# Four graph layers on one core: a turned copy of x from memory, the attention product over 66 columns of v, and work moved between the vector, scalar and GpSimd engines

## The chip, the cores and the metric

One core of a Trainium2 chip runs the whole kernel. The core has TensorE (PE in the rows: matmuls, into eight accumulator banks of PSUM), VectorE (DVE), ScalarE (ACT), GpSimd (POOL) and SyncE (SP), which here only issues DMAs. Each engine takes its instructions in the order in which they were written and waits at semaphores. The metric is the device time of one execution in microseconds.

## The reference

64 independent elements, each with x of 128 x 384 and an adjacency matrix of 128 x 128, go through four layers. Each adds its result to x and normalises:

```
x = layernorm(x + L0(x, adj))    # attention, 12 heads of 32, masked by adj
x = layernorm(x + L1(x, adj))    # two inner layers: u_left, u_right, exp, mix, norm, relu
x = layernorm(x + L2(x, adj))    # two inner layers: softmax(h h^T) * adj, two triangles and a diagonal
x = layernorm(x + L3(x, adj))    # attention, 12 heads, -adj as bias, output projection
...
attn = delta / (jnp.sum(delta, axis=-1, keepdims=True) + 1e-10)      # L2
out  = softmax(scores) @ v, per head                                  # L0 and L3
```

All inputs and the output are float32. There are 19 weights of 384 x 384.

## The kernel before, in words

**Numbers in two halves.** A float32 value is kept as the sum of two float16 numbers, a high and a low half. A product of two such operands is three matmuls: high by high, high by low, low by high. The two halves of a weight (`w_hi`, `w_lo`) are made once, at the start. Three staging buffers take the weights from memory; ScalarE makes the high half of each (L826), VectorE the low half (L1075), and then the next weight may be loaded into the buffer. For x and for the attention's probabilities ScalarE makes the high half (`turn`, L855; `scores`, L876) and GpSimd the low half (L739, L750).

**Projections.** An element needs 19 projections. Each takes 9 matmuls of 384 columns (`project_natural`, L966 to L968, 11 of the 19) or 27 of 128 columns (`project_across`, L957 to L959, 8 of the 19). Their stationary or moving operand is x turned by 128 x 128 blocks. The turning is a DMA transpose from SBUF to SBUF, issued by SP: `turn` 0 for layer 0, 1 and 2 for layer 1, 3 and 4 for layer 2, 5 and 6 for layer 3. `turn` 0 needs x from memory, its two halves, and the transpose.

**Attention.** It runs in six groups of four heads (`scores` 0 to 2 in layer 0, 3 to 5 in layer 3). A group's probabilities are turned by a DMA transpose, and then `attend` multiplies them by v: for each head three matmuls of 33 columns (L1009 to L1011; 32 of v, and a column of ones that gives the row sum). So an element has 6 x 4 x 3 = 72 of them. ScalarE copies the 4 x 33 columns out of PSUM (L881), after which the bank may be used again (for groups 0, 1, 3 and 4; in groups 2 and 5 the bank takes later results first). `divide` (VectorE) then divides by the row sum.

**Small steps.** `minus_adj` (GpSimd, L778) makes -adj. `sums` (GpSimd, L783 and L785) makes the row scale of layer 2, twice for an element, between `delta_di` (VectorE, L1191) and the ScalarE instruction that applies it (L892).

**What sets the order.** Seven elements are under way at a time, each in its own buffers ("units"; the seventh, `last_unit`, takes the place of the staging buffers). A planner in the file goes through all steps of all 64 elements with a table of wanted times (`PARTS`, `SHIFTED`, `PERIOD`) and of costs, and writes each engine's list of steps; it also gives out the eight PSUM banks (`BANKS_AT`), and PE waits for the last reader of a bank (`READ_BY`, `bank_is_read`). SP's list holds the loads of x and adj (`load`), the transposes and the stores.

Of the kernel before, what the change touches and what calls it, by code (L numbers as in the profile page):

```python
# [9 lines left out]
ALU = mybir.AluOpType  # L10
# [39 lines left out]
def piece_of(row):  # L50
# [5 lines left out]
PERIOD = 22.1046  # L56

SHIFTED = {
# [30 lines left out]
}  # L89

ARRIVES = {("load", 0): 2.20, ("load", 1): 2.90, ("load", 2): 4.50, ("load", 3): 6.10, ("load", 4): 7.70, ("load", 5): 9.30, ("weight", 0): 6.60, ("weight", 1): 9.10, ("weight", 2): 11.60, ("beta", 0): 9.00}
# [6 lines left out]
    (SCALAR, "project", 6): (-1139.485, 0.370, 0.570, ((PE, "project", 6),), ()),  # L98
    (POOL, "low", 12): (-1064.435, 0.880, 1.120, ((SCALAR, "project", 12),), ()),
    (SCALAR, "project", 3): (-808.553, 0.387, 0.680, ((PE, "project", 3),), ()),  # L100
    (SCALAR, "turn", 5): (-805.152, 0.413, 0.600, ((SCALAR, "norm", 2),), ()),
    (SCALAR, "project", 16): (-788.183, 0.370, 0.570, ((PE, "project", 16),), ()),
    (VECTOR, "centre", 2): (-782.333, 0.525, 0.670, ((SCALAR, "inner_spread", 2),), ()),
    (SCALAR, "inner_spread", 3): (-721.090, 0.800, 0.920, ((VECTOR, "inner", 3),), ()),
    (SCALAR, "norm", 2): (-719.448, 0.598, 0.740, ((POOL, "residual", 2),), ()),
    (VECTOR, "u_gcn", 0): (-703.337, 0.680, 0.800, ((PE, "u_gcn", 0), (POOL, "sides", 0)), ()),
    (POOL, "bias", 8): (-684.003, 0.955, 1.090, ((SCALAR, "project", 8),), ()),
    (SCALAR, "u_di", 0): (-676.934, 0.342, 0.674, ((VECTOR, "u_di", 0),), ()),
    (SCALAR, "project", 15): (-632.329, 0.371, 0.570, ((PE, "project", 15),), ()),
    (SYNC, "turn", 3): (-624.273, 1.240, 3.600, ((POOL, "turn", 3),), ()),  # L110
    (POOL, "residual", 3): (-617.593, 1.050, 1.150, ((SCALAR, "spread", 3),), ()),
    (VECTOR, "add_bias", 0): (-617.157, 0.460, 0.720, ((PE, "project", 0),), ((SYNC, "store", 0),)),
    (SCALAR, "spread", 0): (-549.209, 0.830, 0.950, ((VECTOR, "residual", 0),), ()),
    (SCALAR, "turn", 3): (-542.795, 0.413, 0.600, ((SCALAR, "norm", 1),), ()),
    (POOL, "sums", 0): (-457.777, 0.870, 0.950, ((VECTOR, "delta_di", 0),), ()),
# [316 lines left out]
def sequence(engine):  # L432

    return ORDER[engine]
# [868 lines left out]
```

## Time and profile before

| | |
|---|---|
| time, median of 3 runs | 2648.01 us (2646.37 to 2648.55) |
| the profiled execution's own time | 2648.33 us |
| its span, first to last instruction | 2646.3 us |
| mean granted TensorE clock | 0.984 |
| PE busy | 95% of the span, 33856 matmuls |
| POOL, DVE, ACT busy | 84%, 80%, 78% |
| mean busy share of the DMA engines, 800 to 2440 us | 0.53 |

A matmul is shown from its start to its modelled end, and matmuls overlap, so their cost is read from start to start. "L957" is line 957 of the kernel. A wait is put down to the instruction that released it last.

### The profile page before, as it was taken

What the parts mean: (1) busy time and instruction counts of PE and PEld (TensorE: products, weight loads), DVE (VectorE), ACT (ScalarE), POOL (GpSimd) and SP (SyncE); (2) the same over time, 40 slices, a digit from 0 to 9 for tenths busy, and PEclk for the clock granted to TensorE, in tenths of its full rate; (3) what the DMA queues carried; (4) which work ended last, traced back from release to release, by engine and by line L of the source; (5) the groups of instructions that cost most, each with busy time, mean ns of one, the idle gap of its engine ahead of it and who ended that gap; (6) DMA issues with size and microseconds to landing.
All of it is one profiled execution on the core that took longest, in us unless ns stands there. A gap on an engine that the chain in (4) does not pass through costs nothing.

```text
span 2646.3 us, 91774 instructions
## 1 busy us (share of the span) xinstructions
PE 2513.5 (95%) x33856; PEld 1892.1 (71%) x33856; DVE 2112.3 (80%) x8230; ACT 2075.7 (78%) x5844; POOL 2230.9 (84%) x3340
## 2 busy tenths in 40 slices
PE   5799999999999999999999999999999999999985
PEld 4667677777777777777777777777777777777753
DVE  6687787877778888888888888888888888888874
ACT  6667877778778888888888788788788888888765
POOL 5488888888888898898888888888888888888874
PEclk9899999999999999999999999999999999999997
DMA  6834545545445555545545555554545555554533
GB/s 176 176 68 83 97 85 97 96 83 97 89 87 97 95 90 97 97 89 95 97 89 100 93 90 98 96 91 93 96 95 92 93 99 88 96 97 88 94 55 71
DMA packets 846822, 251.63 MB, mean 95 GB/s; under 512 B 805552, under 2 KB 845616, under 8 KB 846384
## 3 DMA queue, kind: packets, MB, share of 16 engines
q1 hardware_dynamic: 837920, 230.83, 50.3%
q10 hardware_dynamic: 8464, 14.94, 1.9%
q8 instruction: 277, 4.54, 0.7%
q14 instruction: 161, 1.32, 0.2%
HBM read 35.92 MB, written 12.58 MB: 18 GB/s over the span
## 4 chain that ended last, share of the span: by engine, by line
POOL 35%; PE 23%; DVE 16%; ACT 13%; issue 7%; DMA 5%; SPq 1%; DVEq 0%; ACTq 0%; POOLq 0%
POOL region L750 6%; ACT region L870 5%; DMA region<-region 4%; POOL region L739 4%; DVE region L1138 4%; PE bank L966 3%; PE bank L957 3%; PE bank L968 3%; PE bank L967 3%; PE bank L959 3%; PE bank L958 3%; ACT region L876 3%; POOL ab L766 3%; POOL region L790 2%; DVE small L1144 2%
## 5 line engine op out<-in xcount | busy, mean ns | idle before, releaser
L957 PE MATMUL bank<-region,w_hi 128*128 128x128 f16 x3960 | 690.4, 220 | 35.6 <-DVE w_lo L1075 14.0
L959 PE MATMUL bank<-region,w_lo 128*128 128x128 f16 x3960 | 690.0, 220 | 0.0
L958 PE MATMUL bank<-region,w_hi 128*128 128x128 f16 x3960 | 690.0, 220 | 0.0
L966 PE MATMUL bank<-w_hi,region 128*128 128x384 f16 x1815 | 595.5, 328 | 10.4 <-DMA region<-region 9.2
L967 PE MATMUL bank<-w_lo,region 128*128 128x384 f16 x1815 | 594.3, 327 | 0.0
L968 PE MATMUL bank<-w_hi,region 128*128 128x384 f16 x1815 | 594.2, 327 | 0.0
L750 POOL TENSOR_TENSOR region<-region 128x512 f16<-128x512 f32 x330 | 382.9, 1161 | 117.7 <-ACT region L876 116.6
L870 ACT ACTIVATE region<-region,small 128x128 f32<-128x128 f32 x1320 | 419.2, 389 | 53.6 <-DVE small L1144 44.1
L957 PEld LDWEIGHTS bank<-region,w_hi 128*128 128x128 f16 x3960 | 389.4, 98 | 60.8 <-issue 36.2
L958 PEld LDWEIGHTS bank<-region,w_hi 128*128 128x128 f16 x3960 | 389.8, 98 | 14.8 <-issue 9.9
L959 PEld LDWEIGHTS bank<-region,w_lo 128*128 128x128 f16 x3960 | 389.9, 98 | 0.0
L1138 DVE CUSTOM_DVE_ANT_0 region<-bank,mask 128x128 f32<-128x128 f32 x1320 | 303.8, 285 | 98.0 <-PE bank L996 87.8
L968 PEld LDWEIGHTS bank<-w_hi,region 128*128 128x128 f16 x1815 | 178.3, 98 | 119.0 <-issue 2.4
L966 PEld LDWEIGHTS bank<-w_hi,region 128*128 128x128 f16 x1815 | 177.9, 98 | 119.0 <-DMA region<-region 10.2
L967 PEld LDWEIGHTS bank<-w_lo,region 128*128 128x128 f16 x1815 | 178.3, 98 | 100.2 <-issue 12.3
L739 POOL TENSOR_TENSOR region<-x,region 128x384 f16<-128x384 f32 x220 | 202.3, 921 | 54.7 <-ACT region L855 54.1
L860 ACT ACTIVATE ab<-bank 128x384 f16<-128x384 f32 (+1 forms) x440 | 212.5, 484 | 28.7 <-PE bank L959 20.7
L876 ACT ACTIVATE region<-region 128x512 f16<-128x512 f32 x330 | 208.0, 630 | 24.3 <-DMA region<-region 0.9
L1123 DVE SCALAR_TENSOR_TENSOR ab<-bank,ab 128x384 f16<-128x384 f32 x330 | 181.9, 553 | 38.7 <-ACT ab L860 35.4
L1100 DVE SCALAR_TENSOR_TENSOR z<-bank,rows 128x384 f32<-128x384 f32 x275 | 152.0, 553 | 51.1 <-PE bank L968 43.4
L1240 DVE SCALAR_TENSOR_TENSOR bank<-bank,small,rows 128x384 f32<-128x384 f32 x220 | 137.2, 625 | 27.4 <-POOL small L803 22.2
L1009 PE MATMUL bank<-v,region 128*128 128x33 f16 x1320 | 131.9, 179 | 26.8 <-DMA region<-region 21.2
(246 smaller groups left out, 8238.0 us busy)
## 6 DMA issues: line engine op xcount, KB each, us to landing
region<-region SPq DMA_TRANSPOSE x825, 3.0
last_unit<-w_dram ACTq DMA_DIRECT2D x19, 576.0 KB, 6.2
x<-x_dram SPq DMA_DIRECT2D x55, 192.0 KB, 2.3
out_dram<-region SPq DMA_DIRECT2D x55, 192.0 KB, 2.2
adj<-adj_dram SPq DMA_DIRECT2D x55, 64.0 KB, 2.2
mask<-adj_t_dram SPq DMA_DIRECT2D x55, 64.0 KB, 2.4
rows<-rows_dram ACTq DMA_DIRECT2D x5, 576.0 KB, 4.4
last_unit<-last_unit SPq DMA_TRANSPOSE x135, 3.1
```

The lines of the kernel that those rows point to most:

```text
L739: pool.tensor_tensor(flat[u][:, 1, :], src[u], flat[u][:, 0, :], ALU.subtract).then_inc(low_made.of(i), 1)
L750: pool.tensor_tensor(p_hl[u][:, 1, :], e_at[u], p_hl[u][:, 0, :], ALU.subtract).then_inc(low_made.of(i), 1)
L860: act.activation(dst, src, ACT.Copy, scale=scale).then_inc(proj_hi_done.of(i), 1)
L870: last = act.activation(score[u][:, g, :], score[u][:, g, :], ACT.Exp, bias=top[u][:, h:h + 1], scale=-1.0)
L876: act.activation(p_hl[u][:, 0, :], e_at[u], ACT.Copy).then_inc(cast.of(i), 1)
L957: pe.matmul(dst, lhsT=w_hi[:, w, k, cols], rhs=t_hi[u][:, k, :], start=(k == 0), stop=False)
L958: pe.matmul(dst, lhsT=w_hi[:, w, k, cols], rhs=t_lo[u][:, k, :], start=False, stop=False)
L959: last = pe.matmul(dst, lhsT=w_lo[:, w, k, cols], rhs=t_hi[u][:, k, :], start=False, stop=(k == DT - 1))
L966: pe.matmul(dst, lhsT=t_hi[u][:, k, :], rhs=w_hi[:, w, k, :], start=(k == 0), stop=False)
L967: pe.matmul(dst, lhsT=t_hi[u][:, k, :], rhs=w_lo[:, w, k, :], start=False, stop=False)
L968: last = pe.matmul(dst, lhsT=t_lo[u][:, k, :], rhs=w_hi[:, w, k, :], start=False, stop=(k == DT - 1))
L1138: dve.tensor_tensor_reduce(out=score[u][:, g, :], in0=bank("scores", s, i, g)[:, 0:N], in1=(mask_bias if s < DT else minus_adj)[u], scale= ...
```

## The change

Six things change. `x_t_dram`, a copy of x in which the host's layout has the blocks already turned, is a new input: `load_turned` reads it into `z` (free at that time), ScalarE writes the turned high half from it and GpSimd the turned low half, and `turn` 0 has no DMA transpose. The plain x and adj are loaded by `load`, which waits on SP for ScalarE's part of `turn` 0. The next element's `load_turned` waits for the last normalisation of the element seven before; the load of x waited for its last sum. The turned x of elements 3 to 6 (`i` in 2 to 5) waits on SP for the third weight. The high halves of weights 4, 6, ..., 18 in the order of loading are made by GpSimd, 8 of the 19. `attend` multiplies a head's high probabilities by the high and low v in one matmul of 66 columns; the two parts of 33 are added by VectorE, which now is the bank's last reader. `minus_adj` goes from GpSimd to ScalarE, `sums` from GpSimd to VectorE. The tables of wanted times are new, so all five lists are in another order.

```diff
-PERIOD = 22.1046
+PERIOD = 21.7472
...
+def HIGH_BY(n):
+    return POOL if n >= STAGES and n % 2 else SCALAR
...
-           "attend": lambda s: {DT - 1: (VECTOR, "residual", 0), 2 * DT - 1: (VECTOR, "divide", 1)}.get(s, (SCALAR, "attend", s)),
+           "attend": lambda s: {DT - 1: (VECTOR, "residual", 0), 2 * DT - 1: (VECTOR, "divide", 1)}.get(s, (VECTOR, "attend", s)),
...
+        def two_parts(made):
+            return made[:, 0:2 * GO].rearrange("p (h a c) -> p h a c", a=2, c=HS)
...
-            def load(i, k):
+            def load_turned(i, k):
+                if i in range(2, UNITS - 1):
+                    sp.wait_ge(w_loaded[STAGES - 1], 16)
                 if i == UNITS - 1:
                     sp.wait_ge(w_lo_made, NW)
                 if i >= UNITS:
-                    sp.wait_ge(*mixed_out.at(i - UNITS, "added", 3))
+                    sp.wait_ge(*scalar_done.at(i - UNITS, "normed", 3))
+                sp.dma_start(x_t[i % UNITS], x_t_d[i]).then_inc(loaded.of(i), 16)
+            def load(i, k):
+                sp.wait_ge(*cast.at(i, "x", 0))
                 sp.dma_start(x[i % UNITS], x_d[i]).then_inc(loaded.of(i), 16)
                 sp.dma_start(adj[i % UNITS], adj_d[i]).then_inc(loaded.of(i), 16)
...
+            def weight(i, w):
+                n = PLACE[w]
+                pool.wait_ge(w_loaded[n % STAGES], 16 * (n // STAGES) + 16)
+                pool.tensor_scalar(w_hi[:, w, :, :].rearrange("p t o -> p (t o)"), w_stage[n % STAGES], WSCALE, None, ALU.mult)\
+                    .then_inc(w_hi_by_pool, 1)
...
+                if k == 0:
+                    pool.tensor_tensor(t_lo[u], x_t[u], t_hi[u], ALU.subtract).then_inc(low_made.of(i), 1)
+                    return
...
-            def minus_adjacency(i, k):
-                pool.tensor_scalar(minus_adj[u], adj[u], -1.0, None, ALU.mult).then_inc(gpsimd_done.of(i), 1)
-            def denominator(i, layer):
-                pool.tensor_scalar(col(u, DENOM), col(u, ZSUM), 1e-10, col(u, DSUM), ALU.mult, ALU.add).then_inc(gpsimd_done.of(i), 1)
-                pool.tensor_tensor(col(u, INVERSE), col(u, DENOM), constant(MINUS_ONE), ALU.pow).then_inc(gpsimd_done.of(i), 1)
...
                 if k == 0:
-                    act.wait_ge(*loaded.at(i, "in"))
-                    src = x
+                    act.wait_ge(*loaded.at(i, "turned"))
+                    act.activation(t_hi[i % UNITS], x_t[i % UNITS], ACT.Copy).then_inc(cast.of(i), 1)
+                    return
...
-                act.activation(z_at[u][:, t * GO:(t + 1) * GO], bank("attend", s, i)[:, 0:GO], ACT.Copy).then_inc(scalar_done.of(i), 1)
+                act.activation(o_un[u][:, t * HG:(t + 1) * HG, :], two_parts(bank("attend", s, i))[:, :, 0, :], ACT.Copy).then_inc(scalar_done.of(i), 1)
...
+            def minus_adjacency(i, k):
+                act.activation(minus_adj[u], adj[u], ACT.Copy, scale=-1.0).then_inc(scalar_done.of(i), 1)
...
-                pe.wait_ge(*landed.at(i, "x", TURN_OF[w]))
+                if TURN_OF[w] == 0:
+                    pe.wait_ge(*low_made.at(i, "x", 0))
+                else:
+                    pe.wait_ge(*landed.at(i, "x", TURN_OF[w]))
...
-                    dst = bank("attend", s, i)[:, g * HS:(g + 1) * HS]
+                    dst = two_parts(bank("attend", s, i))[:, g, :, :]
                     h = HG * t + g
-                    pe.matmul(dst, lhsT=pt_hi[u][:, g, :], rhs=v_hi[u][:, h, :], start=True, stop=False)
-                    pe.matmul(dst, lhsT=pt_hi[u][:, g, :], rhs=v_lo[u][:, h, :], start=False, stop=False)
-                    last = pe.matmul(dst, lhsT=pt_lo[u][:, g, :], rhs=v_hi[u][:, h, :], start=False, stop=True)
+                    pe.matmul(dst, lhsT=pt_hi[u][:, g, :], rhs=v_both[u][:, :, h, :], start=True, stop=False)
+                    last = pe.matmul(dst[:, 0, :], lhsT=pt_lo[u][:, g, :], rhs=v_hi[u][:, h, :], start=False, stop=True)
...
+            def attend(i, s):
+                u, t = i % UNITS, s % DT
+                heads = o_un[u][:, t * HG:(t + 1) * HG, :]
+                dve.wait_ge(*scalar_done.at(i, "o", s))
+                dve.tensor_tensor(heads, two_parts(bank("attend", s, i))[:, :, 1, :], heads, ALU.add).then_inc(numbers.of(i), 1)
...
+                dve.wait_ge(*numbers.at(i, "row sum", layer))
+                dve.tensor_scalar(col(u, DENOM), col(u, ZSUM), 1e-10, col(u, DSUM), ALU.mult, ALU.add).then_inc(numbers.of(i), 1)
+                dve.wait_ge(*numbers.at(i, "denominator", layer))
+                dve.reciprocal(col(u, INVERSE), col(u, DENOM)).then_inc(mixed_out.of(i), 1)
```

PE, the first `attend` of the program, of before. The block of four heads is 12 matmuls, each with its own stationary operand:

```order
184 L1009 MATMUL bank<-v,region 128x33
185 L1010 MATMUL bank<-v,region 128x33
186 L1011 MATMUL bank<-v,region 128x33
187 L1009 MATMUL bank<-v,region 128x33
188 L1010 MATMUL bank<-v,region 128x33
189 L1011 MATMUL bank<-v,region 128x33
```

The same block of the changed kernel, two matmuls for a head:

```order
312 L1042 MATMUL bank<-v,region 128x66
313 L1043 MATMUL bank<-v,region 128x33
314 L1042 MATMUL bank<-v,region 128x66
315 L1043 MATMUL bank<-v,region 128x33
316 L1042 MATMUL bank<-v,region 128x66
317 L1043 MATMUL bank<-v,region 128x33
```

Two of three 33-column matmuls have become one of 66, in all 24 heads of an element; the block also stands later, behind 311 rows instead of 183.

DVE in the steady part, at `delta_di` (L1191, an instruction and the read of its sum) and the use of the row scale (L1197), of before:

```order
1894 L1184 TENSOR_REDUCE small<-bank 128x1
1895 L1186 TENSOR_SCALAR small<-small 128x1
1896 L1191 ISA bank,small<-bank,adj 128x128
1897 L1191 ISA small 128x1
1898 L1123 SCALAR_TENSOR_TENSOR last_unit<-bank,last_unit 128x384
1899 L1100 SCALAR_TENSOR_TENSOR z<-bank,bias_across 128x384
```

The like place of the changed kernel (L1222 to L1224 are L1184 and L1186 of before, L1229 is L1191, L1155 is L1123, L1239 is L1197):

```order
2031 L1222 TENSOR_REDUCE small<-bank 128x1
2032 L1224 TENSOR_SCALAR small<-small 128x1
2033 L1155 SCALAR_TENSOR_TENSOR last_unit<-bank,last_unit 128x384
2034 L1182 TENSOR_TENSOR z<-bank,z 128x132
2035 L1229 ISA bank,small<-bank,adj 128x128
2036 L1229 ISA small 128x1
2037 L1232 TENSOR_SCALAR small<-small 128x1
2038 L1234 RECIPROCAL small<-small 128x1
2039 L1155 SCALAR_TENSOR_TENSOR last_unit<-bank,last_unit 128x384
2040 L1239 SCALAR_TENSOR_TENSOR region<-bank,small,region 128x128
```

The add of an `attend` (L1182) and the two small instructions of `sums` (L1232, L1234) have come into VectorE's list; a bank of `attend` is free only when L1182 has run.

PE at the program's start, of before: the first projections are those of k and q of element 1, in 27 matmuls each (rows 1 to 54), and v's comes third:

```order
52 L957 MATMUL bank<-region,w_hi 128x128
53 L958 MATMUL bank<-region,w_hi 128x128
54 L959 MATMUL bank<-region,w_lo 128x128
55 L966 MATMUL bank<-w_hi,region 128x384
56 L967 MATMUL bank<-w_lo,region 128x384
```

The changed kernel's first rows from the sixth on:

```order
6 L998 MATMUL bank<-w_hi,region 128x384
7 L996 MATMUL bank<-w_hi,region 128x384
8 L997 MATMUL bank<-w_lo,region 128x384
9 L998 MATMUL bank<-w_hi,region 128x384
10 L987 MATMUL bank<-region,w_hi 128x128
11 L988 MATMUL bank<-region,w_hi 128x128
```

The projection of v, whose weight is loaded first, has moved from the third place to the first; q's and k's follow.

## Rows read from the trace of the kernel before

**Rows 1.** The profile's page: span, and busy time, share and instructions of each engine.

```profile
span 2646.3 us, 91774 instructions
PE 2513.5 (95%) x33856; PEld 1892.1 (71%) x33856; DVE 2112.3 (80%) x8230; ACT 2075.7 (78%) x5844; POOL 2230.9 (84%) x3340
```

**Rows 2.** Busy time of each engine by stretch: start, middle, end.

```profile
core 0: us, PE busy (x) PEld busy (x) DVE busy (x) ACT busy (x) POOL busy (x), PEclk, DMA share, GB/s
0.00:66.16 66.16, 37.33 (x630) 30.71 (x630) 41.13 (x164) 41.77 (x92) 38.81 (x50) 0.92 0.69 176
66.16:132.32 66.16, 49.62 (x710) 42.25 (x711) 40.12 (x133) 43.48 (x111) 32.66 (x49) 0.82 0.89 176
...
800.00:2440.00 1640.00, 1617.60 (x22042) 1220.68 (x22043) 1362.80 (x5334) 1329.14 (x3792) 1442.83 (x2166) 1.00 0.53 94
```

**Rows 3.** PE's waits, 800 to 2448 us: total us, times, longest.

```profile
PE bank L957 <- DVE region L1117: 7.2, 27, 0.4
PE bank L982 <- DMA region<-region: 3.7, 5, 1.7
...
PE bank L957 <- ACT z L881: 0.3, 1, 0.3
```

**Rows 4.** PE by time, 1200 us: start us, length us, line, matmul.

```profile
1200.74 0.22 PE L957 MATMUL bank<-region,w_hi 128*128 128x128 f16 x1
...
1202.24 0.18 PE L1009 MATMUL bank<-v,region 128*128 128x33 f16 x1
...
1202.55 0.22 PE L957 MATMUL bank<-region,w_hi 128*128 128x128 f16 x1
...
1209.71 0.33 PE L966 MATMUL bank<-w_hi,region 128*128 128x384 f16 x1
...
1211.18 0.18 PE L1009 MATMUL bank<-v,region 128*128 128x33 f16 x1
...
1211.48 0.22 PE L957 MATMUL bank<-region,w_hi 128*128 128x128 f16 x1
```

**Rows 5.** Groups by line: busy us, mean ns | idle before, releaser.

```profile
L1171 DVE TENSOR_TENSOR region<-bank,region 128x128 f32<-128x128 f32 x110 | 31.5, 287 | 19.6 <-PE bank L984 17.0
L1111 DVE SCALAR_TENSOR_TENSOR mask<-adj,minus_beta,mask 128x128 f32<-128x128 f32 x55 | 46.9, 853 | 1.9
L1186 DVE TENSOR_SCALAR small<-small 128x1 f32<-128x1 f32 x110 | 16.9, 154 | 3.8
L1237 DVE RECIPROCAL small<-small 128x1 f32<-128x1 f32 x110 | 18.1, 164 | 3.8
L892 ACT ACTIVATE region<-bank,small 128x128 f16<-128x128 f32 x110 | 40.5, 368 | 29.1 <-POOL small L785 29.0
L785 POOL TENSOR_TENSOR small<-small,numbers_in 128x1 f32<-128x1 f32 x110 | 60.6, 551 | 9.1
L778 POOL TENSOR_SCALAR mask<-adj 128x128 f32<-128x128 f32 x55 | 29.6, 538 | 6.4 <-DVE region L1179 2.0
L783 POOL TENSOR_SCALAR small<-small 128x1 f32<-128x1 f32 x110 | 29.5, 268 | 14.5 <-DVE small L1191 4.6
```

**Rows 6.** All engines by time, start of the program.

```profile
6.32 2.40 ACT L826 ACTIVATE w_hi<-last_unit 128x1152 f16<-128x1152 f32 x2
...
7.61 1.36 DVE L1075 SCALAR_TENSOR_TENSOR w_lo<-last_unit,w_hi 128x1152 f16<-128x1152 f32 x1
...
10.36 0.35 DVE L1111 SCALAR_TENSOR_TENSOR mask<-adj,minus_beta,mask 128x128 f32<-128x128 f32 x1
...
14.03 0.27 PE L957 MATMUL bank<-region,w_hi 128*128 128x128 f16 x1 [14.03 <-DVE w_lo L1075]
```

**Rows 7.** PE's waits, 66 to 132 us.

```profile
PE bank L1009 <- DMA region<-region: 9.7, 2, 8.4
```

**Rows 8.** DMA issues: count, KB each, median us to landing.

```profile
region<-region SPq DMA_TRANSPOSE x825, 3.0
...
x<-x_dram SPq DMA_DIRECT2D x55, 192.0 KB, 2.3
```

More of the change, by code:

```diff
@@ new lines @@
+    (SCALAR, "project", 4): (-168.158, 0.370, 0.570, ((PE, "project", 4),), ()),
+    (VECTOR, "scores", 4): (-168.002, 1.520, 1.640, ((PE, "scores", 4), (POOL, "scores", 3)), ()),
+    (VECTOR, "attend", 2): (-167.513, 0.200, 0.320, ((SCALAR, "attend", 2),), ()),
+    (SCALAR, "spread", 0): (-162.815, 0.830, 0.950, ((VECTOR, "residual", 0),), ()),
+    (POOL, "scores", 2): (-162.359, 1.150, 1.420, ((SCALAR, "scores", 2),), ()),
+    (VECTOR, "masks", 0): (-162.157, 0.600, 0.900, ((SYNC, "load", 0),), ()),
@@ new lines @@
+    (POOL, "turn_delta", 0): (-134.489, 1.120, 1.360, ((SYNC, "delta", 0),), ()),
+    (POOL, "low", 12): (-133.248, 0.880, 1.120, ((SCALAR, "project", 12),), ()),
+    (POOL, "low", 14): (-132.669, 0.880, 1.120, ((SCALAR, "project", 14),), ()),
+    (PE, "attend", 1): (-131.935, 0.240, 0.420, ((SYNC, "scores", 1),), ()),
+    (VECTOR, "residual", 0): (-129.797, 0.480, 0.620, ((VECTOR, "divide", 0), (POOL, "bias_x", 0)), ()),
+    (VECTOR, "inner", 3): (-129.719, 0.560, 0.720, ((PE, "mix", 3), (POOL, "bias", 13), (VECTOR, "delta_low", 1)), ()),
@@ new lines @@
+    (PE, "project", 16): (-42.579, 1.513, 1.710, ((SYNC, "turn", 5),), ()),
+    (PE, "scores", 3): (-38.912, 0.360, 0.610, ((VECTOR, "project", 15), (VECTOR, "project", 16), (POOL, "low", 17)), ()),
+    (SCALAR, "attend", 5): (-38.052, 0.170, 0.300, ((PE, "attend", 5),), ()),
+    (POOL, "bias_x", 1): (-34.757, 0.955, 1.239, ((POOL, "turn", 5),), ()),
+    (VECTOR, "add_bias", 12): (-32.157, 0.460, 0.560, ((PE, "project", 12),), ()),
+    (SCALAR, "project", 15): (-31.131, 0.371, 0.570, ((PE, "project", 15),), ()),
@@ new lines @@
+    (PE, "scores", 4): (-29.806, 0.360, 0.610, ((SCALAR, "scores", 3),), ()),
+    (POOL, "turn", 5): (-26.947, 0.867, 1.109, ((SCALAR, "turn", 5),), ()),
+    (PE, "attend", 3): (-25.115, 0.240, 0.420, ((SYNC, "scores", 3),), ()),
+    (VECTOR, "add_bias", 14): (-22.651, 0.460, 0.560, ((PE, "project", 14), (POOL, "low", 12)), ()),
+    (PE, "scores", 5): (-22.495, 0.360, 0.610, ((SCALAR, "scores", 4),), ()),
+    (PE, "attend", 4): (-18.344, 0.240, 0.420, ((SYNC, "scores", 4),), ()),
+    (VECTOR, "u_di", 1): (-14.833, 0.364, 0.632, ((PE, "u_di", 1),), ()),
@@ new lines @@
+    (PE, "attend", 5): (-14.225, 0.240, 0.420, ((SYNC, "scores", 5),), ()),
+    (POOL, "residual", 1): (-13.470, 1.050, 1.150, ((SCALAR, "spread", 1),), ()),
+    (POOL, "low", 1): (-11.860, 0.880, 1.130, ((SCALAR, "project", 1),), ()),
+    (SCALAR, "project", 10): (-11.059, 0.370, 0.570, ((PE, "project", 10),), ()),
+    (PE, "project", 18): (-5.758, 1.466, 1.660, ((SYNC, "turn", 6),), ()),
+    (VECTOR, "gain", 0): (-1.227, 0.919, 1.243, ((POOL, "inner", 0),), ()),
+    (SCALAR, "turn", 4): (-0.725, 0.412, 0.600, ((VECTOR, "gain", 2),), ()),
@@ new lines @@
+    (SYNC, "load", 0): (174.509, 0.900, 3.000, ((SCALAR, "turn", 0),), ()),
+    (SYNC, "scores", 3): (180.466, 1.240, 4.000, ((POOL, "scores", 3),), ()),
+    (SYNC, "turn", 1): (190.310, 1.240, 3.600, ((POOL, "turn", 1),), ()),
+    (VECTOR, "residual", 2): (198.299, 0.480, 0.620, ((VECTOR, "gain", 3),), ()),
+    (SCALAR, "project", 8): (223.983, 0.370, 0.570, ((PE, "project", 8),), ()),
+    (VECTOR, "attend", 5): (248.019, 0.200, 0.320, ((SCALAR, "attend", 5),), ()),
+    (SCALAR, "turn", 2): (276.390, 0.413, 0.600, ((VECTOR, "gain", 0),), ()),
@@ new lines @@
+    (SCALAR, "project", 9): (488.569, 0.420, 0.530, ((VECTOR, "add_bias", 9),), ()),
+    (POOL, "residual", 0): (501.685, 1.050, 1.150, ((SCALAR, "spread", 0),), ()),
+    (SYNC, "delta", 0): (508.513, 1.250, 3.000, ((VECTOR, "delta_low", 0),), ()),
+    (VECTOR, "scores", 5): (513.500, 1.520, 1.640, ((PE, "scores", 5), (POOL, "scores", 4)), ()),
+    (SCALAR, "minus_adj", 0): (522.480, 0.190, 0.300, ((VECTOR, "delta_gcn", 1),), ()),
+    (POOL, "bias_x", 0): (538.163, 0.961, 1.245, ((SYNC, "load", 0),), ()),
@@ L621, in graph_layers @@
         gpsimd_done = signal("gpsimd_done", POOL, lambda name, k: {
-            "turn_delta": ("triangles",), "sides": ("upper", "lower"), "minus_adj": ("minus",),
-            "sums": ("sum", "row scale"),
+            "turn_delta": ("triangles",), "sides": ("upper", "lower"),
             "inner": ("inner root",) if k < 2 else ("variance", "inner root"),
@@ L814, in _ @@
             for name, k, i in sequence(POOL):
-                {"turn": turn, "bias_x": bias_x, "bias": bias, "low": low, "scores": scores, "sides": sides, "minus_adj": minus_adjacency, "sums": denominator, "turn_delta": turn_delta,
+                {"weight": weight, "turn": turn, "bias_x": bias_x, "bias": bias, "low": low, "scores": scores, "sides": sides, "turn_delta": turn_delta,
                  "inner": inner, "residual": residual}[name](i, k)
```

427 lines of the change are left out of this document (195 added, 232 removed), and 60 rows, old and new, of the table SHIFTED.

## The prediction

> **What bounds the kernel now.** I read the page first, then the stretches, then PE's waits, and last single matmuls in order of time. The page shows PE busy for 95% of the span, ahead of the other engines [rows 1]. A mean over a start, a middle and an end says little, so the stretches come next. From 800 to 2440 us PE is busy for 1617.6 of 1640 us, at the full clock (1.00, its level of 2.4 GHz) [rows 2]. An element has 33856 / 64 = 529 matmuls, so the 22042 of this stretch are 41.67 elements, and one takes 39.36 us, of which PE is idle for 0.54. In the same stretch DVE works 32.7 us for an element, ACT 31.9 and POOL 34.6 (each sum over 41.67). PE is the limit, and the waits confirm it: in 1648 us the largest group is 7.2 us, behind a bank that DVE reads; waits for a transposed operand are 3.7 us, and a bank that ACT's copy of `attend` frees holds PE up once, for 0.3 us [rows 3]. The start is different. In its first 132 us PE is busy for 37.3 + 49.6 us, so 45 us are idle, 14.03 of them before the first matmul, and the granted clock is 0.92 and 0.82 [rows 2, 6]. So in the middle only less PE work counts, and at the start only an earlier chain.
>
> **The 66 columns.** Since PE's matmuls overlap, I take them from start to start. 27 matmuls of 128 columns last from 1200.74 to 1202.24, 55.6 ns each; 12 of 33 columns from there to 1202.55, and another 12 from 1211.18 to 1211.48, 25.4 ns each in the mean; 9 of 384 columns from 1209.71 to 1211.18, 163.3 ns each [rows 4]. Between 128 and 384 a column costs (163.3 - 55.6) / 256 = 0.421 ns. Down that line 33 columns would take 15.6 ns; they take 25.4, so there is a floor below which a matmul with its own stationary operand does not come. 66 columns stand on the line at 55.6 - 62 x 0.421 = 29.5 ns, just above the floor, and that is my value, since the line is that of matmuls of one kind and the floor explains the one point off it. A head then costs 29.5 + 25.4 = 54.9 ns where three matmuls cost 76.2. The difference, 21.3 ns, comes 24 times in each of 64 elements: 1536 x 21.3 = **32.7 us**. Bounds: at the floor (25.4) it is 1536 x 25.4 = 39.0; on a straight line between the points of 33 and 128 columns (35.9 ns) 22.9; at the price of two matmuls of 33 columns nothing.
>
> No row has a matmul of 66 columns. The Trainium skill, page "TensorE: Matmul & The Clock Gate", section "Wait — 56ns, not 53.3ns?", states one price: columns over 2.4 GHz and about 2.5 ns, and never below about 25 ns from start to start. By it 66 columns would be estimated at 30.0 ns and the term at 32.0 us. The trace agrees with the page's floor (25.4 ns for 33 columns).
>
> **What is added to DVE and taken from POOL.** Six adds for an element, of 128 x 132 with one operand in PSUM: the nearest row is L1171, 128 x 128 from PSUM and SBUF, 287 ns; 6 x 0.287 = 1.72 us. `sums` there: a TENSOR_SCALAR of one column (154 ns) and a RECIPROCAL of one (164 ns), twice, 0.64 us [rows 5]. DVE goes from 32.7 to 35.1 us. POOL loses `minus_adj` (538 ns) and `sums` (2 x (268 + 551) ns), 2.18 us, and goes to 32.4. ACT gains `minus_adj`; its nearest row is L892, 368 ns, so 32.3. With PE's element at 39.36 - 0.51 = 38.85 us, DVE is then at 90%, POOL and ACT at 83%. None is over the limit, so I cost all this at nothing in the middle; what hides it is PE's own 38.3 us of work. If that cover failed, the 2.36 us of DVE would be worth up to 151 us over 64 elements, which is why the bank rival below is needed. The six adds could be dearer: a DVE instruction whose inputs all lie in SBUF (L1111) took 0.35 us while POOL stood still and 853 ns in the mean [rows 5, 6]. L1171, with one input in PSUM, shows 287 ns in the mean over a run in which POOL is busy 84% of the time, so I take that price.
>
> The rule behind this is in the Trainium skill, page "SBUF — State Buffer", section "Who interferes with whom": a DVE instruction with two inputs in SBUF contends with GpSimd's reads, one with at most one does not (outside its two-port modes). The trace agrees: 853 against 350 ns for the first kind, 287 ns for the second. It lowers the chance that DVE becomes the limit, and changes no term.
>
> **The turned x and SP.** One of 15 transposes of an element goes (3.0 us from issue to landing), and a plain load of 192 KB comes (2.3 us) [rows 8]. In the middle PE waits for transposes for only 3.7 us in 1648 [rows 3], so nothing is gained there. The turned x may start later, since it waits for the last normalisation of the element seven before; with seven elements under way that is hidden by the six others. `load` puts a wait for ACT into SP's list, and queued behind it are the transposes and stores of other elements. At nothing as long as ACT has made the half by then; a rival below has its price.
>
> **The start.** PE's first matmul waited until 14.03 for the low half of a weight: its first projection is k's, whose weight comes third. Now v's is first, and its low half was ready at 7.61 + 1.36 = 8.97 us [rows 6]. The turned x is in time for that, since its two halves need no transpose. From 9.0 to 14.03 PE can do the projections of v and q, which cost 1.47 + 1.50 us at the full clock [rows 4], and up to twice that if PE begins at the lower of its clock's two levels, 1.2 GHz (the mean grant of the first 66 us is 0.92, which is not all at the upper one [rows 2]). So what was to be done behind 14.03 is less by 2.97 us at least, and by the whole 5.06 us at most. I take **4.0 us**. Moving x of elements 3 to 6 behind the weights can only bring the weights forward, which is within that bound. The high half of a weight takes ACT 1.2 us (L826, two in 2.40) [rows 6]; on POOL a one-input instruction of 128 columns took 538 ns [rows 5], so 1152 columns take at most nine times that, 4.8 us, and at least ACT's 1.2. Eight weights are up to 39 us of POOL, which is idle for 27 + 33 us of the two first stretches [rows 2]. I take that as hidden, since the weights from the fourth on are used only after the first elements' layer 0; if they were late, the weights would be up to 3.6 us later each, and what of that PE sees is part of the range.
>
> **The end.** The last element's `attend` has one more DVE instruction before `divide`: + 0.3 us. The lists of the last elements are in another order, which no row prices; I take nothing, and 12 us to either side.
>
> **The sum.** The profiled execution's own time is 2648.3 us, 0.3 above the median of 2648.0 and 2.0 above its span. 2648.3 - 32.7 - 4.0 + 0.3 = **2612 us**.
>
> **The rivals.**
> *The start gives more.* If the chains of the first elements, and not just the first matmul, come forward, part of the 45 us of idle PE in the first 132 us goes too. For it: the one longest wait there is 8.4 us for a transpose [rows 7], and six transposes fewer are issued at the start. Against it: that one is a transpose of probabilities, which stay. With 20 of the 45 us gone: 2592.
> *SP stands in its own way.* `load` waits on SP for ACT. If this held a needed transpose up by 0.3 us of PE time for each element, 64 x 0.3 = 19 us come back: 2631. For it: the landing of the turned x alone takes 2.3 us [rows 8]. Against it: PE waits for transposes in the middle for almost nothing [rows 3].
> *The bank is held longer, and the kernel is slower.* In groups 0, 1, 3 and 4 of each element VectorE's add now frees the bank, 4 x 64 = 256 times. ACT's copy, which freed it, held PE up for 0.3 us in 1648 [rows 3]. If the add stood last each time, by its own 0.287 us, it would cost 73 us: 2685. This decides from 0.14 us for each bank (36.4 / 256). For it: DVE at 90%, in order, with whole groups of scores ahead of an add. Against it: eight banks, and the present waits for banks.
> *The 66 columns save nothing.* If they cost as two matmuls of 33, only the start is left: 2645, within 0.2%. Against it: the line through 128 and 384 columns.
>
> **How the numbers follow.** The forecast 0.56, with its own range of 2600 to 2626 (22.9 or 39.0 instead of 32.7, and the end); the better start 0.17; SP 0.14; the bank 0.08; no saving 0.05. The range of 8 in 10 reaches down to the better start with the columns at the floor (2592 - 6.3) and up to the SP case with the columns at 35.9 ns (2631 + 9.8): 2586 to 2641. It leaves out the bank, the case without a saving and the edges. A change of 0.2%, 5.3 us, is about what a measurement of this kernel can tell from none. Faster by more than that: 0.56 + 0.17 + 0.14 = 0.87; within: 0.05; slower: 0.08.
>
> **What would show it.** Right: a start-to-start time near 29.5 ns for L1042 and 25.4 for L1043; 33856 - 1536 = 32320 matmuls; an element of 505 matmuls in about 38.9 us from 800 to 2440 us, with PE still near 98.6% busy; the first matmul near 9 us. Wrong: L1042 near 50 ns; PE idle for over 1 us of an element behind L1182 or behind transposes; DVE over 92% in the middle; a start or an end with clearly more idle PE than the 45 us of the first 132.

## The result and the profile after

The changed kernel takes 2699.37 us (median of three, 2693.83 to 2709.49). Against the kernel before that is a ratio of 1.0203, 95% interval 1.0173 to 1.0233: slower by 51 us, where 2612 was forecast.

The profile is that of the execution of 2709.49 us. The page of the changed kernel, span and busy engines, answers to [rows 1]:

```profile
span 2707.4 us, 89085 instructions
...
PE 2517.7 (93%) x32320; PEld 1869.3 (69%) x32320; DVE 2230.0 (82%) x8870; ACT 2077.5 (77%) x5900; POOL 2123.6 (78%) x3028
```

The same kernel by stretch, as [rows 2]:

```profile
0.00:66.16 66.16, 38.63 (x570) 29.44 (x570) 40.74 (x148) 36.00 (x84) 45.40 (x49) 0.88 0.66 176
66.16:132.32 66.16, 42.60 (x519) 36.13 (x520) 39.53 (x131) 38.91 (x101) 47.97 (x51) 0.68 0.76 157
...
800.00:2440.00 1640.00, 1583.98 (x20636) 1179.41 (x20633) 1399.26 (x5632) 1311.02 (x3758) 1326.20 (x1920) 1.00 0.53 92
```

Count in elements. At 132 us before had done 1340 / 529 = 2.53, the changed kernel 1089 / 505 = 2.16, so it is 0.38 of an element (15 us) behind, and the granted clock of the two first stretches is 0.88 and 0.68, where it was 0.92 and 0.82. In the middle its 20636 matmuls are 40.86 elements of 40.13 us, against 39.36 before: 32 us more over this stretch alone. PE is idle for 1.37 us of an element, where it was 0.54; it is shown as busy for 1583.98 / 40.86 = 38.76 us, where it was 38.82.

PE by time in the changed kernel: one `attend`, eight matmuls from 1203.20 to 1203.43:

```profile
1203.20 0.19 PE L1042 MATMUL bank<-v,region 128*128 128x66 f16 x1
1203.23 0.18 PE L1043 MATMUL bank<-v,region 128*128 128x33 f16 x1
...
1203.43 0.32 PE L996 MATMUL bank<-w_hi,last_unit 128*128 128x384 f16 x1
```

That is 57.5 ns for a head against 76.2 [rows 4]; 1536 x 18.7 = 28.7 us of PE's work did go, 0.45 us an element. From start to start L1042 takes 30 ns, as forecast, and L1043 27 in place of 25.4 (medians of the stretch from 800 to 2440 us). That the busy time fell by only 0.06 us an element lies in what it counts: a matmul is shown for 0.18 to 0.33 us, the next may start 25 to 163 ns after it, and a wait that fits in between is shown as busy. PE's waits in the first 66 us, and the two groups of DVE and POOL that the prediction priced:

```profile
PE bank L996 <- DVE w_lo L1107: 8.6, 1, 8.6
PE bank L1042 <- DMA region<-region: 7.8, 1, 7.8
```

```profile
L1182 DVE TENSOR_TENSOR z<-bank,z 128x132 f32<-128x132 f32 x330 | 93.3, 287 | 54.6 <-ACT z L906 54.2
L763 POOL TENSOR_SCALAR w_hi<-last_unit 128x1152 f16<-128x1152 f32 x8 | 26.0, 3255 | 0.5
```

Each single price held (first matmul at 8.6 us, an add 287 ns, a weight on POOL 3.26 us), and the sum did not. In the middle no wait of PE is behind L1182; its largest are small and of many kinds:

```profile
PE bank L1015 <- DMA region<-region: 7.4, 9, 1.5
PE bank L996 <- DVE ab L1155: 6.3, 12, 0.5
```

### The profile page after: what moved, and what is told of

The parts are those of the page before. It is cut to its first block, busy times and chain, and to the rows that moved or that the text cites. A ratio compares the mean times of both kernels' runs of the same rounds, so it can differ in the third digit from the quotient of the medians.

```text
span 2707.4 us, 89085 instructions
## 1 busy us (share of the span) xinstructions
PE 2517.7 (93%) x32320; PEld 1869.3 (69%) x32320; DVE 2230.0 (82%) x8870; ACT 2077.5 (77%) x5900; POOL 2123.6 (78%) x3028
## 4 chain that ended last, share of the span: by engine, by line
PE 37%; DVE 19%; ACT 17%; POOL 11%; DMA 8%; issue 5%; SPq 2%; DVEq 0%; ACTq 0%; POOLq 0%
PE bank L996 6%; PE bank L998 5%; PE bank L997 5%; DMA region<-region 5%; ACT region L895 5%; PE bank L987 4%; PE bank L989 4%; PE bank L988 4%; ACT region L901 3%; POOL region L786 2%; DVE region L1170 2%; DVE bank L1282 1%; POOL region L773 1%; PE bank L1029 1%; ACT region L929 1%
## 5 line engine op out<-in xcount | busy, mean ns | idle before, releaser
L988 PEld LDWEIGHTS bank<-region,w_hi 128*128 128x128 f16 x3960 | 390.9, 99 | 18.6 <-issue 12.4
L1170 DVE CUSTOM_DVE_ANT_0 region<-bank,mask 128x128 f32<-128x128 f32 x1320 | 303.3, 285 | 41.3 <-PE bank L1029 30.2
L1155 DVE SCALAR_TENSOR_TENSOR ab<-bank,ab 128x384 f16<-128x384 f32 x330 | 180.4, 550 | 51.2 <-ACT ab L885 50.3
L773 POOL TENSOR_TENSOR region<-x,region 128x384 f16<-128x384 f32 x165 | 152.9, 927 | 14.9 <-ACT region L880 14.7
L791 POOL TENSOR_TENSOR ab<-z,ab 128x384 f16<-128x384 f32 x165 | 151.6, 920 | 15.4 <-ACT ab L885 14.9
L1282 DVE SCALAR_TENSOR_TENSOR bank<-bank,small,rows 128x384 f32<-128x384 f32 x220 | 137.4, 624 | 18.6 <-POOL small L827 11.3
```

The lines of the kernel that those rows point to most:

```text
L988: pe.matmul(dst, lhsT=w_hi[:, w, k, cols], rhs=t_lo[u][:, k, :], start=False, stop=False)
L1155: dve.scalar_tensor_tensor(low_of(i % UNITS, w), src, scale, hi, ALU.mult, ALU.subtract)\
L1170: dve.tensor_tensor_reduce(out=score[u][:, g, :], in0=bank("scores", s, i, g)[:, 0:N], in1=(mask_bias if s < DT else minus_adj)[u], scale= ...
```

## The experiments

All were timed beside the kernel before; where one leaves out part of the computation, its paragraph says so. "Orders" are the fixed lists of every engine that the planner writes.

**A. Edits undone, the orders of the changed kernel kept.** Four theories were open: (1) the seven units are a closed loop, so a later start of the turned x lengthens the period; (2) DVE's work; (3) the newly written orders; and the prediction's own, PE's work.

*Turned x in another buffer, loaded early:*

```
-        x_t = [a[:, 0:D].rearrange("p (t n) -> p t n", n=N) for a in z_at]
+        x_t = [a[:, 0:D].rearrange("p (t n) -> p t n", n=N) for a in ab]
...
-                    sp.wait_ge(*scalar_done.at(i - UNITS, "normed", 3))
+                    sp.wait_ge(*attending.at(i - UNITS, "scored", 2 * DT - 1))
...
                     act.wait_ge(*loaded.at(i, "turned"))
+                    if i >= UNITS:
+                        act.wait_ge(*mixed_out.at(i - UNITS, "added", 3))
```

> The changed kernel, every engine's order kept, with turned x in another buffer (the one of a and b, free after the third scores of layer 3) so that it is loaded before the last normalisation of seven elements earlier and only the copy of ScalarE waits, for the last residual. Theory 1 (seven units in a closed loop: the period is a unit's cycle over 7): norm 3, 4.9 us, and the load, 2.3 to 3 us, leave a cycle of 280 us; 0.7 to 1.1 us less for each of some 57 elements, 40 to 65 us less than 2699: 2635 to 2660. Theory 2 (VectorE's added work makes the small waits) and theory 3 (the new order of the rows is worse): nothing they name is touched, 2690 to 2705.

Measured 2702 us, ratio 1.0197 (1.0168 to 1.0226): no gain. Theory 1 falls, as far as it goes through norm 3 and the load.

*Three matmuls of 33 columns and no add:*

```
-                    pe.matmul(dst, lhsT=pt_hi[u][:, g, :], rhs=v_both[u][:, :, h, :], start=True, stop=False)
-                    last = pe.matmul(dst[:, 0, :], lhsT=pt_lo[u][:, g, :], rhs=v_hi[u][:, h, :], start=False, stop=True)
+                    pe.matmul(dst, lhsT=pt_hi[u][:, g, :], rhs=v_hi[u][:, h, :], start=True, stop=False)
+                    pe.matmul(dst, lhsT=pt_hi[u][:, g, :], rhs=v_lo[u][:, h, :], start=False, stop=False)
+                    last = pe.matmul(dst, lhsT=pt_lo[u][:, g, :], rhs=v_hi[u][:, h, :], start=False, stop=True)
...
-                dve.tensor_tensor(heads, two_parts(bank("attend", s, i))[:, :, 1, :], heads, ALU.add).then_inc(numbers.of(i), 1)
```

> The changed kernel, every order kept, with the three 33-column matmuls for each head again and ScalarE's copy as last reader, without the six adds of VectorE. Theory 1: TensorE gets its 0.45 us an element back as work but had it idle; the two adds on the path of a unit (2.5 us in a cycle) go, 2.5/7 x 57 = 20 us less: 2675 to 2700. The view of the prediction (TensorE's work sets the middle): 29 us more, 2720 to 2735. Theory 2 (VectorE): 1.7 us an element less on VectorE, 20 to 50 us less: 2650 to 2680.

Measured 2698 us, 1.0187 (1.0167 to 1.0207), the same as with 66 columns. So 29 us more of PE's work cost nothing here, or as much as the adds did.

*The 66 columns without the adds:* ScalarE's copy is the last reader; the product with the low half of v is left out.

```
-                dve.tensor_tensor(heads, two_parts(bank("attend", s, i))[:, :, 1, :], heads, ALU.add).then_inc(numbers.of(i), 1)
...
-                        pe.wait_ge(*numbers.at(j, "heads", n))
+                        pe.wait_ge(*scalar_done.at(j, "o", n))
```

> The changed kernel in its orders without the adds, the same part left out of the result. The three 33-column matmuls without the adds gave 2698; with 29 us less of TensorE's work and a third of it counting: 2685 to 2690. If the adds were what made the changed kernel slow: 2640 to 2660.

Measured 2691 us, 1.0167 (1.0150 to 1.0184). Against the changed kernel the adds are worth some 8 us; against the kernel above, 29 us of PE's work some 7, both near what can be told apart.

*All high halves of the weights on ScalarE*, at the places in its list that POOL's had by time:

```
+for w, part in HIGHS_BEFORE.items():
+    ORDER[POOL].remove(("weight", w, 0))
+    ORDER[SCALAR].insert(ORDER[SCALAR].index(part), ("weight", w, 0))
```

> The changed kernel with all high halves of the weights on ScalarE again; every other step keeps its place. If the eight products of GpSimd (3.26 us each, and the slower low halves beside them) make the start 10 to 13 us late: 2685 to 2692. If the start is late by the order or by x behind the weights: 2695 to 2702.

*Turned x of elements 2 to 5 not behind the third weight:*

```
-                if i in range(2, UNITS - 1):
-                    sp.wait_ge(w_loaded[STAGES - 1], 16)
```

> The changed kernel, orders kept, with turned x of elements 2 to 5 loaded at once and not behind the third weight. If x behind the weights makes the start late (10 us at the end of the first element, 3 of them by GpSimd's weights): 2690 to 2694. If the first weights then come later by as much as x comes earlier: 2697 to 2705.

Measured 2696 us, 1.0183 (1.0164 to 1.0203), and 2698 us, 1.0191 (1.0167 to 1.0216). Neither can be told from the changed kernel.

*All of that undone together* (33 columns, ScalarE's weights, early buffer):

> The changed kernel in its own orders with all that was undone singly undone together: three 33-column matmuls and no add, ScalarE's high halves of the weights, turned x in the early buffer. If the order is what is left: 2685 to 2697. If each edit was hidden by the others: 2650 to 2675.

Measured 2690 us, 1.0169 (1.0148 to 1.0191). By 132 us it had done 1300 / 529 = 2.46 elements, nearly as many as before, so most of the late start came from these edits; in the middle an element still took 39.97 us.

**B. The kernel before, in its own orders.**

*The load waits for POOL's last root, some 2.2 us later:*

```
-                    sp.wait_ge(*mixed_out.at(i - UNITS, "added", 3))
+                    sp.wait_ge(*gpsimd_done.at(i - UNITS, "residual root", 3))
```

> The kernel before, every order kept, with the load of an element waiting for GpSimd's last root of seven elements earlier in place of the last residual: some 2.2 us later in a unit's cycle of 276 us. Theory 1: 2.2/7 = 0.31 us for each of 57 elements, 18 us more than 2648: 2660 to 2670. The view of the prediction (TensorE alone sets the middle, a later load is hidden by the six other elements): 2645 to 2652.

Measured 2720 us, 1.0271 (1.0251 to 1.0291): 72 us, four times what the loop explains. SP's own waits from 800 to 2440 us, before:

```profile
SPq L677 <- DVE z L1256: 68.8, 35, 4.0
```

and with the later load, with PE's waits for transposes behind it:

```profile
SPq L677 <- POOL small L812: 141.9, 35, 4.6
```

```profile
PE bank L982 <- DMA region<-region: 15.1, 19, 1.8
PE bank L1009 <- DMA region<-region: 12.8, 16, 1.9
```

SP stands twice as long at the load, and the transposes queued behind it reach PE late (3.7 us at L982 before [rows 3]). The prediction's rival of SP in its own way is a real mechanism of this kernel, and dear.

*One product left out:* of three matmuls for a head two stay; that of the high weights with the low half of v is left out.

```
-                    pe.matmul(dst, lhsT=pt_hi[u][:, g, :], rhs=v_lo[u][:, h, :], start=False, stop=False)
```

> The kernel before with the product of the high weights and the low half of v left out: two matmuls of 33 columns for each head in place of three, 1536 fewer, and nothing else, no order, no wait and no other engine, is changed. If TensorE's own work sets the middle of the kernel before: 1536 x 25.4 ns = 39 us less, 2605 to 2615. If the chains of the elements set it as much (theory 3b: TensorE's work and what it waits for are in balance in a written order, and work saved on one side is only idle): 2630 to 2648.

Measured 2635 us, 0.9943 (0.9917 to 0.9969): 12 us by the medians, 15 by the ratio, of 39. In the middle almost none do; its stretch has 21088 / 505 = 41.76 elements of 39.27 us (39.36 before), with the work saved as idle time:

```profile
800.00:2440.00 1640.00, 1598.96 (x21088) 1198.66 (x21088) 1361.03 (x5343) 1329.12 (x3802) 1445.74 (x2175) 1.00 0.53 94
```

*The 66 columns alone*, the add put into DVE's order where the plan has ScalarE's copy end; and the same *without the add* (same part left out):

```
+for i in range(B):
+    for s in range(2 * DT):
+        put(VECTOR, ("attend", s, i), DONE[(SCALAR, "attend", s), i])
```

> The kernel before with the 66-column products alone, all orders kept, the six adds put into VectorE's order where the copy of ScalarE ends by the plan. Theory 3, and the prediction's term: TensorE's work falls by 0.45 us an element (29 us) and the order of before lets it count: 2615 to 2635. If the adds or a longer held bank cost: 2650 to 2685. If the work saved only becomes idle, as the three 33-column products gave no more time in the order of after: 2644 to 2652.

> The kernel before with the 66-column products and without the adds: ScalarE copies the first part alone, so the product of the high weights with the low half of v is left out of the result. TensorE's work is less by 29 us, nothing else is more. From the kernel with one matmul of a head left out (39 us less work, 12 to 15 us less time): 9 to 12 us less, 2635 to 2640, which puts the adds at some 40 us. If TensorE's 66 columns have a cost of their own: 2645 or more.

Measured 2677 us, 1.0120 (1.0103 to 1.0136), and 2630 us, 0.9939 (0.9924 to 0.9954). PE's 29 us are worth 17, and the adds cost 47. The middle of the two, with the adds and without:

```profile
800.00:2440.00 1640.00, 1582.42 (x20753) 1186.61 (x20751) 1390.17 (x5513) 1311.20 (x3742) 1426.93 (x2138) 1.00 0.53 93
```

```profile
800.00:2440.00 1640.00, 1605.54 (x21101) 1205.29 (x21100) 1363.89 (x5356) 1330.61 (x3806) 1446.25 (x2176) 1.00 0.53 94
```

PE's waits from 800 to 2440 us in the kernel with adds (L1170 is the add) say how:

```profile
PE bank L978 <- DVE z L1170: 18.6, 27, 1.7
PE bank L1017 <- DVE z L1170: 8.5, 30, 0.4
...
PE bank L978 <- DVE last_unit L1170: 2.0, 4, 0.6
...
PE bank L1017 <- DVE last_unit L1170: 1.4, 4, 0.6
```

With two rows under 1 us that is 31.4 us behind a bank that the add frees, over 20753 / 505 = 41.1 elements: 0.76 us each. The element takes 39.91 us with adds and 39.25 without, 0.66 more (some of these waits stand in place of others that the kernel without adds has). This is the wait of the prediction's bank rival; the 47 us lie between the 36 from which it decides and its full 73.

*Adds only for the first two attends of a layer* (the last one keeps 33 columns); and *all six, those of the first two 1 us later:*

```
-    for s in range(2 * DT):
+    for s in (0, 1, DT, DT + 1):
```

> The 66-column products in the orders of before for the first two of the three attends of each layer alone; the last one, whose copy the division waits for, keeps three matmuls of 33 columns and no add. If the add costs because it stands on an element's path (copy, add, division, residual, norm, transposition of turn 1, for which TensorE waited 33 times in the kernel with all six): two thirds of the 29 us of TensorE's work count, 2630 to 2642. If VectorE's added work or its stalls in its queue cost: 2655 to 2670.

```
-        put(VECTOR, ("attend", s, i), DONE[(SCALAR, "attend", s), i])
+        put(VECTOR, ("attend", s, i), DONE[(SCALAR, "attend", s), i] + (1.0 if s % DT < DT - 1 else 0.0))
```

> The kernel before with all six 66-column attends and adds (it was 1.2% slower than before), the adds of the first two attends of a layer put 1 us later in VectorE's order. If VectorE stands at the add for ScalarE's copy: 2655 to 2670. If the bank held longer costs: 2680 to 2700. If neither, only VectorE's time: 2672 to 2680.

Measured 2660 us, 1.0052 (1.0039 to 1.0066), and 2815 us, 1.0633 (1.0617 to 1.0649). Two thirds of the 17 us should be kept with four adds, and 13 us were lost, so the four that free a bank cost some 24 us (an estimate from the medians), about half of what all six do. The other two free no bank, but with them PE waits 18.6 us at L978 behind the four's banks and without them 10.9: what they add to DVE's list makes the others late. Of the second kernel I had expected no worse than 2700. PE's waits of it, 800 to 2440 us:

```profile
PE bank L978 <- DVE z L1170: 72.2, 33, 2.6
PE bank L1017 <- DVE z L1170: 28.5, 30, 1.0
PE bank L978 <- DVE last_unit L1170: 8.7, 4, 2.2
```

1 us later in the plan costs 138 us, mostly through the same banks.

*Six additions on a spare tile*, which nobody waits for, in the places of the adds:

```
+                dve.tensor_tensor(spare[:, 1, :], spare[:, 0, :], spare[:, 0, :], ALU.add)
```

> The kernel before with six more additions of VectorE for each element, put in its order where the six adds of the 66-column kernel stand, on a spare tile that nobody waits for and that waits for no other engine (140 columns, no PSUM, estimated 0.2 to 0.29 us each). If VectorE's queue itself is what the adds cost (whatever stands behind them comes later): 2660 to 2675. If only the add's wait and its place on an element's path cost: 2645 to 2653.

Measured 2705 us, 1.0222 (1.0205 to 1.0239). They took more than I meant (min, median and longest ns):

```profile
L1167 DVE TENSOR_TENSOR spare<-spare x384: 292/442/1303, 33.1 to 2685.6; 128x140 f32<-128x140 f32 x192
```

At a mean of 550 ns they are 211 us of DVE; the kernel takes 58 us more, above both ranges. DVE was 83% busy, and time in its list still costs, since PE's waits from 800 to 2440 us for banks that its part `turn` frees grow (7.2 us at the first of the two lines before [rows 3]):

```profile
PE bank L974 <- DVE region L1135: 16.0, 29, 0.6
PE bank L983 <- DVE region L1135: 10.4, 26, 0.5
```

*The other edits alone* (sums, minus adj, turned x, at the places of the plan):

```
+    put(SCALAR, ("minus_adj", 0, i), DONE[(VECTOR, "delta_gcn", 1), i])
+    for part in (("sums", 0, i), ("sums", 1, i), ("minus_adj", 0, i)):
+        ORDER[POOL].remove(part)
...
+        put(SYNC, ("load_turned", 0, i), DONE[(PE, "scores", 2 * DT - 1), i - UNITS])
```

> The kernel before in its orders with the other edits alone: sums on VectorE, minus adj on ScalarE, turned x loaded in place of the first transposition; 33 columns, no add, weights by ScalarE. By the difference of the two kernels so far (2704 less 2677, 27 us): 2665 to 2680. If the edits only hurt together: 2640 to 2655.

*with the 66 columns and the adds:*

> All edits of the change except GpSimd's weights, in the orders of before: 66 columns, sums on VectorE, minus adj on ScalarE, turned x loaded (into the buffer of a and b, with adj, behind the scores of seven elements earlier) and no transposition for it; x is loaded where before it was. Theory 3: the edits are as good as the prediction had them, 2595 to 2630. If the edits themselves cost: 2670 to 2700.

*and with the 66 columns, without the adds* (same part left out):

> All edits in the orders of before (it was 2704) without the six adds, so that the product of the high weights with the low half of v is left out; 66 columns, sums on VectorE, minus adj on ScalarE, turned x loaded, weights by ScalarE. It stands beside the changed kernel without the adds (2691), which has the same work and the new order. If the new order itself is slow: 2625 to 2645. If the edits other than the adds are: 2670 to 2695.

Measured 2654 us, 1.0024 (1.0011 to 1.0037); 2704 us, 1.0216 (1.0201 to 1.0231); and 2641 us, 0.9986 (0.9974 to 0.9998). So the other edits cost 7 us alone and 11 beside the 66 columns, and the adds cost 62 here.

**C. The order alone.** One number of before's tables is changed; every instruction stays.

```
-PERIOD = 22.1046
+PERIOD = 21.7472
```

and, in a second kernel, 22.2000.

> The kernel before with one number of its tables changed, PERIOD, from 22.1046 to the 21.7472 of the changed kernel: no instruction is added or removed, the planner only writes the parts in another order (a part stands some 2 places elsewhere on TensorE, as many as between before and after). Theory 3 (the written order decides; each that is not fitted to the chip makes TensorE wait for banks and transposes): 2670 to 2720. If the order is forgiving and the edits themselves cost the 51 us: 2640 to 2660.

> The kernel before with PERIOD 22.2000 in place of 22.1046, a second order that differs from the first by as much. Theory 3: slower than 2648 too, 2660 to 2720, by another amount than the one with 21.7472. If the order is forgiving: 2640 to 2660.

Measured 2877 us, 1.0867 (1.0851 to 1.0884), and 2712 us, 1.0254 (1.0227 to 1.0280). The first lies far outside both ranges. An order alone can move the time by as much as the dearest edit of the change and by far more; these two show that for orders that nobody fitted, not for the changed kernel's. The middle of the first:

```profile
800.00:2440.00 1640.00, 1510.10 (x19954) 1149.98 (x19954) 1240.30 (x4827) 1210.51 (x3431) 1305.67 (x1960) 0.97 0.47 85
```

That is 19954 / 529 = 37.72 elements: PE is idle for 3.44 us of each, the granted clock is 0.97 where before's is 1.00, and the same matmuls are shown as busy for 40.03 us instead of 38.82. As 38.82 / 0.97 is 40.0, part of the 231 us goes by way of the clock.

## Why the prediction was wrong

**The step that failed** is "in the middle only less PE work counts", and with it "I cost all this at nothing in the middle; what hides it is PE's own 38.3 us of work". With it failed the price of nothing for the newly written lists, which was given without a row. A PE that is 98.6% busy was read as the limit, though short waits are shown as busy too. With 39 us of its work taken away and nothing else changed, the middle went from 39.36 to 39.27 us an element. The page of before had a row that might have warned me, which I didn't use: the chain that ended last, by engine.

```profile
POOL 35%; PE 23%; DVE 16%; ACT 13%; issue 7%; DMA 5%; SPq 1%; DVEq 0%; ACTq 0%; POOLq 0%
```

PE has 23% of it. That share is no price either: in the kernel with the other edits alone POOL has 2.15 us less for each element, and the middle stays at 39.35 us. In the kernel with PERIOD 21.7472, where PE waits most, PE has the most of the chain:

```profile
PE 60%; ACT 11%; DVE 10%; POOL 8%; DMA 6%; issue 4%; SPq 1%; ACTq 0%; DVEq 0%; POOLq 0%
```

It is the run with the product left out that shows PE's work not to be the limit by itself. My reading of it, argued and not shown, is that several engines' lists are tied nearly evenly: then work taken off one is mostly idle time, and what makes a link longer is paid in full.

**The 66 columns**: 32.7 us forecast, 28.7 of PE's work measured, in its bounds; worth 17 us in the orders of before and some 7 in the new ones.

**DVE's adds** had the right length, and their cost was put at nothing. In the orders of before they cost 47 to 62 us, and PE stands at the banks of the rival of the held bank, to which I gave 0.08. But about half of it comes only with the two adds that free no bank, and the spare additions show that time in DVE's list costs by itself. The rival's deciding point, 0.14 us a bank, was passed: 0.76 / 4 = 0.19. I counted it against the bank that there were eight of them and that PE hardly waited. But PE's list and the bank of each product are fixed, and a bank that was free just in time is then late.

**In the changed kernel** that rival doesn't show: no wait of PE in the middle is behind L1182, and the adds cost some 8 us. **The lists and the adds can't be priced apart.** With all other edits in place (the left column leaves out a product, as said above):

| | without the adds | with the adds |
|---|---|---|
| orders of before | 2641 us | 2704 us |
| orders of the changed kernel | 2691 us | 2699 us |

Without the adds the new lists cost 50 us; with them they cost nothing that can be told (2704 against 2699). In the old lists the adds cost 62, in the new ones 8. So either is enough for nearly all of the loss: the new lists take the adds at little cost and lose as much elsewhere. (The upper row differs too in who makes the weights' high halves and in the buffer of the turned x, which undone singly in the new orders gave 3 and nothing, and in `load`'s wait on SP, which no run undoes. A pair that differs in the order and in what hangs on SP's loads alone, 33 columns and no adds with the other edits: 2654 and 2690.) The prediction priced the moved lists only at the end, at nothing and 12 us to either side; that bound should have stood on every stretch. The middle of the pair without the adds is 21038 / 505 = 41.66 elements before's way and 20685 / 505 = 40.96 the new way:

```profile
800.00:2440.00 1640.00, 1601.55 (x21038) 1202.85 (x21038) 1383.51 (x5504) 1331.46 (x3834) 1355.16 (x1957) 1.00 0.53 94
```

```profile
800.00:2440.00 1640.00, 1586.19 (x20685) 1182.63 (x20684) 1363.35 (x5403) 1315.38 (x3772) 1329.11 (x1927) 1.00 0.54 92
```

39.37 and 40.04 us an element, 0.67 apart; 0.28 of it is time that is shown as busy (38.44 and 38.72). PE goes over to matmuls of another shape 33 times an element in both, and there the time lies. Counted in the traces from start to start, above what the quickest tenth of each kind of passage takes, PE loses 1.1 us an element at these passages in the orders of before and 1.8 in the new (0.7 in the kernel before, 2.0 in the changed kernel).

**The start**: the first matmul came at 8.6 us, as forecast, and the gain was gone by 132 us (0.38 of an element behind, 15 us). Counted the same way, three products give 1259 / 529 = 2.38 elements by then, ScalarE's weights 1193 / 505 = 2.36, the early buffer 1172 / 505 = 2.32 and all together 2.46, against 2.16. The whole program gained up to 3 us by one of them and 10 by all; why the 6 to 9 us that a single one gives at the start come back only in part wasn't taken apart. **The turned x**, costed at nothing, costs nothing that can be seen by the place of its load. **SP** stands at its loads for 79.6 us from 800 to 2440, where it was 80.5, so the rival's wait is no longer than the one it replaced. But PE's waits for transposes rose from 5.3 to 16.0 us in that stretch, 0.26 us an element, near the 0.3 that the rival named; whether through `load` or the new order, no run tells. The kernel with the later load shows what SP costs where it does strike.

**Still open**: why the passages in the new lists cost the 0.67 us, and whether lists exist that take the adds and lose nothing. PE's waits in the new ones are many and none above 7.4 us in 1640, so no one place was found to test. Open too is which loop holds the middle at 39.3 us in the orders of before, with 529 matmuls, with 505, and with less of POOL.

## What to carry to other kernels

A busy share near 100% doesn't make an engine the limit where every engine runs a fixed list, and its share of the chain doesn't settle it either: before building a change leave some of that engine's work out and see how much of it comes back as time. Where an order is written out to fit, price an edit by what it delays (the bank it holds, the queue it stands in), and count a rewritten order as a change of its own with a wide range. Run the new work in the old order and the old work in the new one, all four pairs, and expect that the two prices don't add.

## What the hardware showed

A DVE addition with all inputs in SBUF took 292 ns at its shortest, 442 in the median and up to 1303, in a kernel whose POOL is busy most of the time, while the changed kernel's add, one input in PSUM and nearly as many columns, took 287 in the mean. By the trace, the 38 additions that had GpSimd's work beside them for less than half of their time took 292 to 305 ns, and the 152 that had it for over 95% took 607 in the median. The Trainium skill, page "SBUF — State Buffer", section "Who interferes with whom", says that a VectorE instruction with two inputs in SBUF contends with a GpSimd instruction that reads SBUF, and one with at most one does not; the trace agrees. POOL's own instructions were hardly longer: 2240.9 us busy against 2230.9 before.

A matmul of 66 columns with one of 33, each with its own stationary operand, took 57.5 ns together. The Trainium skill, page "TensorE: Matmul & The Clock Gate", section "Wait — 56ns, not 53.3ns?", prices a matmul at its columns over 2.4 GHz and about 2.5 ns, and never below about 25 ns; by it the pair is estimated at 30.0 + 25 = 55 ns. The trace has 30 and 27: the first agrees, the second lies a little over the page's floor.
